# Taking four natural rows of the adjacency ahead of the first products, and re-ordering the third and fourth layers

### What does this kernel compute?

```python
# layer 1
deg = adj.sum(axis=1); dis = (deg + 1e-8) ** -0.5
x = layernorm(x + (dis[:, None] * adj * dis[None, :]) @ x @ W0.T + b0)
# layer 2: attention on the non-zero entries, 16 tiles of 128 rows
e = where(adj > 0, (x @ edge_w) @ (x @ edge_w).T, NEG_BIG)
x = layernorm(x + (adj * softmax(x @ node_w, 0) * softmax(e, 1)) @ (x @ weight) + b1)
# layer 3: two products with N x N matrices
attn_a, attn_b = sigmoid([adj @ x, x] @ Wa.T + ba), sigmoid([adj @ x, x] @ Wb.T + bb)
h = x @ W_sa
ex = where(adj != 0, exp(-leaky_relu(s_left[:, None] + s_right[None, :], 0.01)), 0)
x_a = ex / (ex.sum(1) + 1e-5) @ h
x = layernorm(x + sigmoid(attn_a * x_a + attn_b * (adj @ (x @ W_gcnb) + b_gcnb)))
# layer 4
x = layernorm(x + adj @ (x @ W3.T + b3))
```

### What does the change do?

Layer 1: natural rows 0 to 3 are loaded ahead of the adjacency units, and the degrees of chunk 0 are their sums (rows 0 and 2 on ACT, 1 and 3 on DVE), taken and raised to the power in pairs of tiles; features are scaled and split in the same pairs. Chunk 0's units 1 to 3 are loaded later, between the natural rows of tiles 8 to 15. Twelve rows of 1 MB are loaded in place of eight. The transform of chunk 2 stands behind the first product, the transposes of chunk 3 behind the third. Layer 3: ACT in place of DVE copies the attention rows out of PSUM and applies the last 0.5x+0.5; the low parts of a chunk's sums are taken earlier in DVE's order; the next chunk's first adjacency half stands before the last attention half. Layer 4: two halves of chunk 1 are worked before the last two of chunk 0, and DVE makes all low parts that POOL made.

```diff
         NS0 = NU - 1
+        naturals = list(range(TC)) + list(range(NT // 2, NT))
...
             load_x(0)
             sp.dma_start(W0T[:, :, :], weight("W0T")).then_inc(w0_loaded, 16)
+            load_natural(0)
+            load_natural(1)
+            load_x(1)
             load_unit(0, 0)
-            load_x(1)
-            load_unit(0, 1)
             load_x(2)
-            load_unit(0, 2)
-            load_unit(0, 3)
-            load_x(3)
+            load_natural(2)
+            load_natural(3)
+            load_unit(1, 0)
             sp.dma_start(asa[:, :], T["a_sa"][0, :].rearrange("(k p) -> p k", p=P),
                          allow_slow_non_contiguous=True).then_inc(gw_loaded, 16)
             sp.dma_start(WsaT, weight("W_saT")).then_inc(gw_loaded, 16)
-            for q in range(NU):
+            for q in range(1, NU):
                 load_unit(1, q)
+            load_x(3)
+            load_unit(0, 1)
             load_natural(8)
             load_natural(9)
+            load_unit(2, 0)
             load_natural(10)
-            load_unit(2, 0)
             load_unit(2, 1)
             sp.dma_start(bias0[:, :], T["b0"].partition_broadcast(P)).then_inc(b0_loaded, 16)
             load_natural(11)
+            load_unit(0, 2)
+            load_natural(12)
             load_unit(2, 2)
+            load_natural(13)
+            load_natural(14)
+            load_unit(0, 3)
+            load_natural(15)
             load_unit(2, 3)
-            for t in range(12, NT):
-                load_natural(t)
             for q in range(NS0):
-                sp.wait_ge(nat_summed[(q + 1) % NS0], naturals_until(NT, (q + 1) % NS0))
-                load_unit(3, (q + 1) % NS0)
+                sp.wait_ge(nat_summed[q], len(naturals) // NS0)
+                load_unit(3, q)
...
+            def scale_pair(i):
+
+                act.wait_ge(dis_ready, i + 1)
+                act.wait_ge(xw_copied, i + 1)
+                for t in (2 * i, 2 * i + 1):
+                    act.activation(UH[:, t, :], raw_features(t), ACT.Copy,
+                                   scale=dis[:, t:t + 1]).then_inc(scaled_high, 1)
+
...
             copy_turned(0)
-            copy_features(0)
+            sum_natural(0)
+            copy_features(0, 0)
+            copy_features(0, 1)
             copy_turned(1)
             high(0)
+            scale_pair(0)
             high(1)
-            copy_features(1)
+            copy_features(1, 0)
+            copy_features(1, 1)
             copy_turned(2)
-            copy_features(2)
-            scale_features(0)
-            copy_turned(3)
+            sum_natural(2)
+            copy_features(2, 0)
+            scale_pair(1)
+            copy_features(2, 1)
             high(2)
             high(3)
+            copy_turned(3)
             for n in range(PAIRS0, len(pairs0)):
                 high(n)
                 if n in rows_summed_after:
                     sum_natural(rows_summed_after[n])
                 if n == 7:
-                    copy_features(3)
+                    copy_features(3, 0)
+                    copy_features(3, 1)
                     scale_features(1)
                     sum_natural(10)
...
             turn_x(1)
             transform(1)
             turn_x(2)
-            transform(2)
-            turn_x(3)
             pe.wait_ge(zeros_made, 1)
             pe.wait_ge(features0, 2)
             for n in range(len(pairs0)):
                 if n == 2:
-                    pe.wait_ge(xt_copied, DK * NC)
+                    pe.wait_ge(xt_copied, DK * 3)
                 product(n)
+                if n == 0:
+                    transform(2)
+                if n == 2:
+                    turn_x(3)
                 if n == 3:
-                    degrees(1)
                     transform(3)
+                    degrees()
                     attention_vectors()
                     pe.wait_ge(xw_copied, 2 * NC)
...
+            def sum_natural(t):
+
+                v.wait_ge(natural_sem(nat_loaded, t), 16 * natural_turn(t) + 16)
+                v.tensor_reduce(deg[:, t:t + 1], natural_slot(t).rearrange("p r n -> p (r n)"), AX_X,
+                                ALU.add).then_inc(natural_sem(nat_summed, t), 1)
+
+            def natural_pair(i):
+
+                for t in (2 * i, 2 * i + 1):
+                    v.wait_ge(natural_sem(nat_summed, t), natural_turn(t) + 1)
+                v.tensor_scalar(dis[:, 2 * i:2 * i + 2], deg[:, 2 * i:2 * i + 2], EPS_DEG, None,
+                                ALU.add).then_inc(deg_read, 1)
+
...
             v.wait_ge(made, 4)
             v.tensor_scalar(zeros[:, :], ones[:, :], 0.0, None, ALU.mult).then_inc(zeros_made, 1)
-            add_degrees(0, 0)
-            add_degrees(0, 1)
-            add_degrees(0, 2)
-            add_degrees(0, 3)
-            sum_degrees(0)
+            sum_natural(1)
+            natural_pair(0)
             low(0)
+            split_tiles((0, 1))
             low(1)
-            degree_columns(0)
+            sum_natural(3)
+            natural_pair(1)
             add_degrees(1, 0)
-            split_features(0)
+            split_tiles((2, 3))
+            add_degrees(1, 1)
             low(2)
             low(3)
             v.wait_ge(gw_loaded, 32)
             for k in range(2 * DK):
                 v.tensor_scalar(avec[:, k * P:k * P + P], ones[:, :], asa[:, k:k + 1], None,
                                 ALU.mult).then_inc(avec_made, 1)
-            add_degrees(1, 1)
             add_degrees(1, 2)
             add_degrees(1, 3)
-            sum_degrees(1)
+            sum_degrees()
             low(4)
             degree_columns(1)
             low(5)
...
         N_W2 = 16 * 9
+        order3 = [(0, h) for h in range(NH - HJ)] + [(1, h) for h in range(HJ)] + \
+                 [(0, h) for h in range(NH - HJ, NH)] + [(1, h) for h in range(HJ, NH)] + \
+                 [(c, h) for c in range(2, NC) for h in range(NH)]
+        place3 = {ch: p for p, ch in enumerate(order3)}
+        B3 = NC * NH
 
         @parts.sync
...
+        def low_half3(v, p):
+            c, h = order3[p]
+            v.wait_ge(half_high, B3 + p + 1)
+            v.tensor_tensor(ML2[:, p % HS, :, :], ring[:, HJ * h:HJ * h + HJ, :],
+                            MH2[:, p % HS, :, :].bitcast(F32), ALU.subtract).then_inc(half_low, 1)
+
         @parts.gpsimd
         def _(pool):
-            for c in range(1, NC):
-                inverse_roots(pool, TC, c - 1, var2, roots2)
-            pool.wait_ge(half_low, NC * NH + 2)
-            for h in range(2, NH - 1):
-                low_half(pool, C3, h, ring[:, HJ * h:HJ * h + HJ, :])
-            inverse_roots(pool, TC, NC - 1, var2, roots2)
-            for h in range(NH - 1, NH):
-                low_half(pool, C3, h, ring[:, HJ * h:HJ * h + HJ, :])
+            for c in range(NC):
+                inverse_roots(pool, TC, c, var2, roots2)
             for c in range(NC):
                 inverse_roots(pool, TC, c, var3, roots3)
 
...
 
             def tanh_mix(c):
                 act.wait_ge(mix_in, c + 1)
-                act.activation(RA[:, :, :], RA[:, :, :], ACT.Tanh, scale=0.5).then_inc(mix_tanh, 1)
+                act.activation(RA[:, :, :], RA[:, :, :], ACT.Tanh, scale=0.5).then_inc(mix_bent, 1)
+                act.wait_ge(mix_bent, c + 1)
+                act.activation(RA[:, :, :], RA[:, :, :], ACT.Copy, scale=0.5, bias=0.5).then_inc(mix_tanh, 1)
+
+            def copy_att_rows(c, j):
+
+                act.wait_ge(rows_out2, c * TC + j + 1)
+                if c:
+                    act.wait_ge(mix_in, c)
+                act.activation(RE[:, j, :], PS[:, 6 + j % 2, 0:D + 1], ACT.Copy).then_inc(att_rows_read, 1)
 
             split_high(act, 0, normed1, high2)
...
                 adj(c, 7)
                 att(c, 5)
                 att(c, 6)
+                if c < NC - 1:
+                    adj(c + 1, 0)
                 att(c, 7)
 
             left_rows(pe, 1)
...
                 att(0, h)
+            adj(1, 0)
+            att(0, NH - 1)
             pe.wait_ge(w2_split, 2)
             pe.wait_ge(left_copied, NC)
 
             def chunk(c):
-                adj(c, 0)
                 adj(c, 1)
                 adj(c, 2)
...
-                adj3(c, 0)
-                adj3(c, 1)
-                rows3(c - 1, 0)
-                rows3(c - 1, 1)
-                adj3(c, 2)
-                rows3(c - 1, 2)
-                rows3(c - 1, 3)
-                for h in range(3, NH):
-                    adj3(c, h)
+            for p, (c, h) in enumerate(order3):
+                adj3(c, h)
+                for d in range(NC - 1):
+                    if p == place3[d, NH - 1] + 2:
+                        if d == 0:
+                            pe.wait_ge(w3_split, 1)
+                        rows3(d, 0)
+                        rows3(d, 1)
+                    if p == place3[d, NH - 1] + 3:
+                        rows3(d, 2)
```

(182 more changed lines are left out.)

25 lines of the change are left out of this document (7 added, 18 removed).

### Where does the old version spend its time?

One profiled execution on the slowest core, in us unless ns is written; L12 is line 12 of the kernel. 1 busy time (PEld: TensorE's weight loads), 2 busy tenths in 40 slices (PEclk: granted clock), 3 DMA queues, 4 the chain that ended last, 5 costly groups with the idle time before them and its releaser, 6 DMA issues.

```text
span 693.3 us, 10424 instructions
## 1 busy us (share of the span) xinstructions
PE 650.1 (94%) x3936; PEld 573.8 (83%) x3936; DVE 574.5 (83%) x1034; ACT 382.6 (55%) x603; POOL 144.2 (21%) x144
## 2 busy tenths in 40 slices
PE   6799999998999999999998889999999998899994
PEld 5699999987899999999876668887887876688883
DVE  2775579698688899999999999899899889775773
ACT  3478543244355656566699878677668343334320
POOL 0121321153033333434334000010010036100000
PEclk9999999999899999999999999999999999999998
DMA  8999531000212222313332332123212353345400
GB/s 312 381 399 363 176 123 46 1 1 23 101 62 101 83 87 97 122 62 122 123 99 64 97 115 91 61 64 108 73 61 62 142 183 108 136 144 194 149 30 30
DMA packets 37632, 83.10 MB, mean 120 GB/s; under 512 B 3152, under 2 KB 9936, under 8 KB 34512
## 3 DMA queue, kind: packets, MB, share of 16 engines
q1 hardware_dynamic: 37584, 82.46, 34.3%
HBM read 80.35 MB, written 2.10 MB: 119 GB/s over the span
## 4 chain that ended last, share of the span: by engine, by line
PE 61%; DVE 25%; issue 7%; ACT 2%; DMA 2%; SPq 1%; POOL 0%; DVEq 0%; POOLq 0%; ACTq 0%
PE PS L497 14%; PE PS L834 10%; PE PS L160 10%; PE PS L1546 9%; PE PS L174 6%; PE PS L805 6%; PE PS L822 3%; DVE Zacc L1661 3%; DVE EL L1597 2%; DVE EM L1589 2%; DMA ring<-adjT 2%; DVE ML L1256 2%; DVE ring L998 1%; DVE WL L1009 1%; DVE UL L1288 1%
## 5 line engine op out<-in xcount | busy, mean ns | idle before, releaser
L1256 DVE TENSOR_TENSOR ML<-ring,MH 128x1024 fp32r<-128x1024 f32 x58 | 71.7, 1239 | 18.1 <-ACT MH L1342 17.5
L201 POOL TENSOR_TENSOR rstd<-rstd,mhalf 128x4 f32<-128x4 f32 x12 | 16.0, 1331 | 320.4 <-DVE rstd L196 320.4
L900 ACT ACTIVATE WH<-PS 128x512 fp32r<-128x512 f32 x64 | 37.8, 593 | 73.1 <-PE PS L822 73.1
L834 PE MATMUL PS<-UH,WH 128*128 128x256 f32 x256 | 76.2, 298 | 0.3 <-DVE WL L1009 0.3
L497 PE MATMUL PS<-UH,MH 128*128 128x256 f32 x256 | 73.5, 287 | 0.2 <-DVE UL L564 0.2
L834 PE MATMUL PS<-UH,WL 128*128 128x256 f32 x256 | 73.3, 286 | 0.0
L834 PE MATMUL PS<-UL,WH 128*128 128x256 f32 x256 | 73.2, 286 | 0.0
L497 PE MATMUL PS<-UL,MH 128*128 128x256 f32 x256 | 73.2, 286 | 0.0
L497 PE MATMUL PS<-UH,AL 128*128 128x256 f32 x256 | 73.2, 286 | 0.0
L1342 ACT ACTIVATE MH<-ring 128x1024 fp32r<-128x1024 f32 x32 | 33.8, 1060 | 54.3 <-PE PS L1546 45.6
L970 POOL TENSOR_TENSOR row_dots<-X,GW 128x256 f32<-128x256 f32 x64 | 51.8, 840 | 49.6 <-DVE X L1043 45.3
(11 more groups left out here) (190 smaller groups left out, 1912.1 us busy)
## 6 DMA issues: line engine op xcount, KB each, us to landing
ring<-adjT SPq DMA_DIRECT2D x20, 1024.0 KB, 5.2
ring<-adj SPq DMA_DIRECT2D x16, 1024.0 KB, 4.8
ring<-adjT SPq DMA_DIRECT2D x32, 512.0 KB, 3.8
A<-adjT SPq DMA_DIRECT2D x12, 1024.0 KB, 11.0
A<-adj SPq DMA_DIRECT2D x8, 1024.0 KB, 13.2
X<-x SPq DMA_DIRECT2D x4, 512.0 KB, 10.2
out<-X SPq DMA_DIRECT2D x4, 512.0 KB, 5.0
bias<-b SPq DMA_DIRECT2D x3, 128.0 KB, 4.6
```

Of the source, the lines that this page charges most:

```text
L834: last = pe.matmul(PS[:, 6 + t % 2, 0:D], w[:, jt, :], u[:, jt, :], start=(jt == 0 and n == 0), stop=(jt == NT - 1 and n == 2))
L900: act.activation(WH[:, UJ * g:UJ * g + UJ, :].rearrange("p t i -> p (t i)"), PS[:, 4 + g % 2, :], ACT.Copy).then_inc(turned_high, 1)
L1256: eng.tensor_tensor(ML2[:, h % HS, :, :], raw, MH2[:, h % HS, :, :].bitcast(F32), ALU.subtract).then_inc(half_low, 1)
```

### How fast was the old version?

| | |
|---|---|
| time, median of 3 executions | 694.25 us (694.0 to 696.7) |
| profiled execution, its own time | 695.13 us |
| span in the profile | 693.3 us |
| PE / DVE / ACT / POOL busy | 650.1 / 574.5 / 382.6 / 144.2 us |
| 0 to 20 us: PE, DVE, ACT busy; DMA | 13.49, 6.03, 7.57 us; 319 GB/s |
| 20 to 40 us | 16.40, 16.64, 10.45 us; 392 GB/s, granted clock 0.91 |
| 40 to 60 us | 19.83, 13.71, 14.29 us; 401 GB/s |
| 60 to 90 us | 30.00, 17.05, 20.80 us; 200 GB/s |
| 350 to 520 us (most of layer 3) | 160.59, 161.78, 130.79 us; 85 GB/s |
| 540 to 570 us | 29.26, 25.59, 11.03 us |
| 570 to 600 us (layer 3 into layer 4) | 24.92, 26.56, 10.84 us; POOL 15.57 us |

### What happened to the run time?

Faster: a run takes 1.6% less time than it did.

The changed kernel takes 683.91 us (median of 4 executions, 683.1 to 685.4) against 694.74 us for the kernel before, timed beside it: a ratio of 0.9842, 95% interval 0.9813 to 0.9872. The profiled execution took 684.69 us, its span is 682.9 us, 10.4 us shorter than before.

What follows compares the result with a forecast made beforehand. Each stage was judged by its own limit: transfers in layer 1, TensorE's waits in layers 3 and 4. 694.25 + 2 - 4 - 4 = 688 us, range 682 to 693.

Steps and rivals of the forecast that it cites:

- the early start is given back: Layer 1: first product starts sooner, but 4 MB more transfers delay chunks 1 and 2; 0 to 4 us lost, put at 2.
- Layer 3: 4 us saved: Layer 3: TensorE's waits for low attention halves (5.4 us) and low sums (3.9 us) shrink, returning 4 us.
- Relief of VectorE: Layer 3: less work on VectorE, which together with the adjacency half moved ahead should return 4 us.
- Layer 4: 4 us saved: Layer 4: two more halves ahead of chunk 0's last features, whose waits are 5.0 us; 4 saved after VectorE's added work.
- cost it some back: Layer 4: six subtractions now on VectorE were taken to cost it part of the gain, leaving 4 us saved; no separate size.
- the second step: Layer 4: the six subtractions moved to VectorE load it and take back some of the gain; no separate size.
- The strongest way to the other side: Transfers delay layer 1 by 6 us; VectorE, more loaded between layers 3 and 4, saves only 4: 696 us; no separate chance.

### Why was the prediction right on the direction and short on the size?

The forecast was 688 us with a range of 682 to 693, as the sum of 2 lost in layer 1, 4 saved in layer 3 and 4 saved in layer 4. The kernel went from 694.74 to 683.91 us. The main cause: TensorE waits less for VectorE in layers 3 and 4, 7.4 us in place of 16.8, and two stretches at 1.2 GHz behind the longest waits, about 1.5 us each, are gone. That is some 12.4 of the 13.8 us by which layers 3 and 4 became shorter (221.5 to 214.6, and 104.9 to 98.0 us); layer 1's new opening cost 3.3 us. All three terms were put too small, by 1.3, 2.9 and 2.9 us, and the first error took back part of the others.

**Layer 1: the early start is given back. Right.** The prediction let the extra 4 MB of natural rows push back what arrives last, and put chunk 1's products at 51.8 us and chunk 2's scaling at 76.6. They came at 50.56 and 75.27, while the first product moved from 30.3 to 20.7. With layer 1 put back as it was, layer 3 starts at 353.3 us in place of 356.6; with only a quarter of the four early rows loaded and summed it starts at 348.9. In the five profiled executions with all four rows, of the changed kernel and of variants of its later layers, the cost is 1.3 to 4.7 us. The 2 us forecast left out that TensorE's wait of 2.06 us for chunk 2's features is followed by a stretch at a granted clock of 0.73, some 1.4 us more. Where that wait was 1.51 and 1.88 us and the clock stayed at 1.00, the cost was 2.0 and 1.3 us; where it was 2.06 to 2.57 us and the clock fell, 3.3 to 4.7. One reading was off: 76.6 us was called some 3 us behind the scaling's old place, which was 71.06 (the start of its row on ScalarE). About 3 us is the distance between 76.6 and the products that need it, which began near 74 us before.

**Layer 3: 4 us saved. The mechanism was right, the term too small.** Waits for low attention halves and low sums fell from 9.3 to 4.1 us. The row of the longest of them, 2.20 us at the end of chunk 0, said nothing of the eight matmuls behind it that took 0.63 us in place of 0.39; they were another 1.5 us. With the next chunk's first adjacency half put back behind the last attention half, layer 3 takes 4.3 us longer, with a wait of 3.39 us and the lower clock behind it. "Relief of VectorE" was the smaller share: with the copies and the scaling back on VectorE, layer 3 takes only 0.9 us longer. A third share is two waits of 1.7 us for low sums, 3.4 us in all, which are gone. They stay gone with the half put back, and with the copies back on VectorE, so neither edit is needed to close them. The earlier place of the low sums and the later one of the layer norm in VectorE's order fit; that part was not run by itself, so its share stays open.

**Layer 4: 4 us saved, with six subtractions that "cost it some back". The sign of the second step was wrong.** Taking the subtractions from POOL relieved VectorE, because POOL had stretched what ran beside it: in the kernel before, a subtraction of 128x1024 elements took 3.36 us in this stretch and took 1.22 without POOL. With POOL's low parts put back and the crossing (two halves of chunk 1 before the last two of chunk 0) kept, layer 4 takes 100.4 us in place of 98.0 and TensorE waits 2.4 us for features. With the crossing alone taken away it takes 99.1 us. Neither brings back the 104.9 us of before: either alone covers most of the same waits, 5.0 us before and 0.3 after, and the stretch at a granted clock of 0.57 behind the longer of them is gone with either.

**The strongest way to the other side** (696 us) had the transfers cost 6 us and the later layers, with VectorE more loaded, save only 4 in all. The cost of the transfers came halfway to that; the second half did not come, since VectorE's own operations became shorter when POOL left.

### What carries over to other kernels?

A wait of TensorE should be priced with what can follow it: here 1.5 us came on top of waits of 2.20 and 3.58 us, and nothing behind waits of 1.7 us. The length alone doesn't tell: nothing followed the 2.4 us that came back with POOL, and the same 2.08 us ahead of the last rows were followed by a granted clock of 0.73 in two profiled executions and by no such fall in the other six. Starting earlier is worth nothing if the bytes that make it possible stand ahead of the transfer that a later stage waits for; follow the last landing of each stage and not the first. Work moved off a helper engine can speed up the engine that takes it, so compare the same operation's duration with and without the helper running beside it before counting the move as load.

### What did the runs show that was not expected?

- VectorE beside POOL: a 128x1024 subtraction from 1.22 to 3.43 us, four 128x256 normalisations from 1.38 to 3.45 us, though POOL works on other tiles.
- The clock fell behind the 2.08 us wait ahead of the last rows in two kernels' profiled executions (granted 0.73, the rest of the span 15.1 and 15.2 us) and not in six others (13.6 to 13.8 us): 1.4 us of scatter from a wait that is the same in all of them.
- The changed opening scatters from 354.6 to 358.0 us between runs that share its code, while the old one ended at 353.3 us twice; the two shortest are those in which the clock did not fall behind the wait for chunk 2's features. That wait is set by when chunk 1's products start (50.15 to 51.30 us in these traces) and when row 15's sum does (73.11 to 73.85), so differences of about a microsecond early on decide it.
